# x and the bias added by VectorE instead of TensorE, and the normalized rows made by ScalarE, in the node batches of a graph layer

### What is the reference?

```python
xn = layernorm(x)
msgs = silu(concat([xn[src], edge_attr]) @ W + b)
agg = segment_sum(msgs, dst)                       # edges are sorted by dst
gnn = (agg - mean(agg)) * rsqrt(var(agg) + 1e-3) * gamma + beta
x = x + gnn + mix(xn)                              # mix: one 256x256 matrix for all nodes, + bout
xf = layernorm(x)
e = argmax(xf @ router_w.T + router_b)             # one of 32 experts per node
x = x + relu(relu(xf @ W1[e] + b1[e]) @ W2[e] + b2[e])
```

### What does the change do?

TensorE no longer adds the bias and x's rows into the mix sums by matmuls. VectorE adds the bias to x's rows in SBUF (`c_rows_bias`, one chunk ahead of the batch), and adds these rows to the sum after `c_sum`. The load of x's rows has its own semaphore and its own place, three chunks later than before. `c_norm` makes a shift, and ScalarE makes the normalized rows from scale and shift (`c_scale`).

```diff
+        def c_load_rows(sp, n, k, m=CB):
+            if later(k):
+                sp.wait_ge(S.rows_added, k)
+            sp.dma_start(c_buf.x_rows[:, 0:m, :], x_tiles[:, bass.ds(n * CB, m), :]).then_inc(S.rows_landed, 16)
 def c_mix(pe, n, k, tiles, m=CB):
-            pe.wait_ge(S.nodes_landed, k * 32 + 32)
+            pe.wait_ge(S.nodes_landed, k * 16 + 16)
...
-                pe.matmul(out_j, c_buf.bias_rows[:, :], c_buf.bias[:, :], start=True, stop=False)
-                pe.matmul(out_j, ident[:, :], c_buf.x_rows[:, j, :], start=False, stop=False)
                 for h in range(KC):
                     ins = pe.matmul(out_j, c_buf.mix_xt[:, j, h * P:(h + 1) * P], c_buf.w_mix[:, h, :],
-                                    start=False, stop=(h == KC - 1))
+                                    start=(h == 0), stop=(h == KC - 1))
+        def c_rows_bias(dve, k, m=CB):
+            dve.wait_ge(S.rows_landed, k * 16 + 16)
+            dve.tensor_tensor(c_buf.x_rows[:, 0:m, :], c_buf.x_rows[:, 0:m, :], c_buf.bias[:, None, :].to_broadcast([P, m, D]),
+                              ALU.add).then_inc(S.rows_biased, 1)
 def c_sum(dve, n, k, m=CB):
...
             ins.then_inc(S.mix_read, 1)
+            dve.wait_ge(S.mix_read, k + 1)
+            dve.wait_ge(S.rows_biased, k + 1)
+            rows = node_rows[:, bass.ds(n * CB, m), 0:D]
+            dve.tensor_tensor(rows, rows, c_buf.x_rows[:, 0:m, :], ALU.add).then_inc(S.rows_added, 1)
 def c_norm(dve, n, k, m=CB):
             c_invert(dve, k, 1, m)
             if later(k):
-                dve.wait_ge(S.turned, k * 2)
+                dve.wait_ge(S.xf_made, k)
+            dve.scalar_tensor_tensor(out=c_buf.shift[:, 0:m], in0=c_buf.moments[:, 0:m, 0], scalar=-1.0, in1=c_buf.rstd[:, 0:m],
+                                     op0=ALU.mult, op1=ALU.mult).then_inc(S.shifted, 1)
...
+        def c_scale(act, n, k, m=CB):
+            act.wait_ge(S.shifted, k + 1)
+            if later(k):
+                act.wait_ge(S.turned, k * 2)
             for j in range(m):
-                ins = dve.tensor_scalar(c_buf.xf[:, j:j + 1, :], node_rows[:, bass.ds(n * CB + j, 1), 0:D],
-                                        c_buf.moments[:, j, 0:1], c_buf.rstd[:, j:j + 1], ALU.subtract, ALU.mult)
+                ins = act.activation(c_buf.xf[:, j:j + 1, :], node_rows[:, bass.ds(n * CB + j, 1), 0:D], ACT.Identity,
+                                     bias=c_buf.shift[:, j:j + 1], scale=c_buf.rstd[:, j:j + 1])
             ins.then_inc(S.xf_made, 1)
...
 # order in the chunk loop: loads (SyncE), then VectorE, then ScalarE
+                        b = batch_at(n, 5)
+                        if b is not None:
+                            c_load_rows(sp, b + 1, b + 1, CB if b + 1 < CN - 1 else C_LAST)
...
+                        b = batch_at(n, -1)
+                        if b is not None:
+                            c_rows_bias(dve, b)
...
                     c_norm(dve, b, b)
+                    c_rows_bias(dve, b + 1, C_LAST)
                     add_blocks(NS - 2)
...
+                        b = batch_at(n, 6)
+                        if b is not None:
+                            c_scale(act, b, b)
...
                     b = CN - 2
+                    c_scale(act, b, b)
                     copy_window(NS - 1)
...
                     c_root(act, b + 1, 1, C_LAST)
+                    c_scale(act, b + 1, b + 1, C_LAST)
```

More of the change, by code:

```diff
@@ L210, in program @@
             rstd = sb("c_rstd", [P, C_LAST])
+            shift = sb("c_shift", [P, C_LAST])
             xf = sb("xf", [P, C_LAST, D])
@@ L219, in program @@
             ones = sb("ones_count", [P, P], F32R)
-            bias = sb("bias", [2 * WINDOW, D], F32R)
-            bias_rows = sb("bias_rows", [2 * WINDOW, P], F32R)
-            bias_row = sb("bias_row", [2 * WINDOW, 2])
+            bias = sb("bias", [P, D])
             ranks = sb("ranks", [P, C_LAST, EXPERTS])
@@ L257, in program @@
             nodes_landed = sem("nodes_landed")
+            rows_landed = sem("node_rows_landed")
+            rows_biased = sem("rows_biased")
+            rows_added = sem("rows_added")
             mix_summed = sem("mix_summed")
@@ L265, in program @@
             xf_made = sem("xf_made")
+            shifted = sem("shifted")
             turned = sem("nodes_turned")
@@ L360, in c_load @@
             sp.dma_start(c_buf.mix_xt[:, 0:m, :], xt_tiles[:, tiles, :]).then_inc(S.nodes_landed, 16)
-            sp.dma_start(c_buf.x_rows[:, 0:m, :], x_tiles[:, tiles, :]).then_inc(S.nodes_landed, 16)
+        def c_load_rows(sp, n, k, m=CB):
+            if later(k):
+                sp.wait_ge(S.rows_added, k)
+            sp.dma_start(c_buf.x_rows[:, 0:m, :], x_tiles[:, bass.ds(n * CB, m), :]).then_inc(S.rows_landed, 16)
         def c_mix(pe, n, k, tiles, m=CB):
-            pe.wait_ge(S.nodes_landed, k * 32 + 32)
+            pe.wait_ge(S.nodes_landed, k * 16 + 16)
             if later(k):
@@ L449, in c_moments @@
             if which == 1:
-                dve.wait_ge(S.mix_read, k + 1)
+                dve.wait_ge(S.rows_added, k + 1)
             dve.sem_inc(tick, 1)
@@ L467, in c_root @@
             act.wait_ge(S.aggregated, k * 2 + which + 1)
+            if which == 0 and later(k):
+                act.wait_ge(S.xf_made, k)
             act.activation(c_buf.rstd[:, 0:m], c_buf.moments[:, 0:m, 1], ACT.Sqrt,
@@ L621, in c_pe, with c_act @@
             c_spread(pe, k)
-        def c_act(act, k, m=CB):
+        def c_act(act, n, k, m=CB):
             c_root(act, k, 0, m)
             c_root(act, k, 1, m)
+            c_scale(act, n, k, m)
             for part in range(2):
@@ L629, in c_dve @@
         def c_dve(dve, n, k, m=CB):
+            c_rows_bias(dve, k, m)
             c_moments(dve, n, k, 0, m)
@@ L784, in _ @@
                             c_load(sp, 0, 0)
+                            c_load_rows(sp, 0, 0)
                             load_biases(sp)
@@ L1141, in make_bias @@
                         dve.tensor_copy(c_buf.ones[:, :], ones[:, :])
[L1142 to L1150, removed]
+                        link(dve.tensor_tensor(c_buf.bias[:, :], beta_rows[:, :], bout_rows[:, :], ALU.add))
                     def find_missed(c):
@@ L1578, in _ @@
                             c_load(sp, n, n + CN)
+                            c_load_rows(sp, n, n + CN)
                         c_load(sp, CN - 1, 2 * CN - 1, C_LAST)
+                        c_load_rows(sp, CN - 1, 2 * CN - 1, C_LAST)
                         sp.wait_ge(S.centred, 2 * CN)
@@ L1600, in _ @@
                         with act.Fori(0, CN - 1) as n:
-                            c_act(act, n + CN)
-                        c_act(act, 2 * CN - 1, C_LAST)
+                            c_act(act, n, n + CN)
+                        c_act(act, CN - 1, 2 * CN - 1, C_LAST)
                     @block.vector
```

### Where does the old version spend its time?

How to read it: one execution, slowest core, us unless ns; L and a number is a source line. 1 busy time by engine, 2 the same in 40 slices (tenths; PEclk the granted TensorE clock), 3 DMA queues, 4 the chain that set the end, 5 groups by cost and what they waited for, 6 DMA issues and landing times. The chain is left out here.

```text
span 1313.6 us, 19340 instructions
## 1 busy us (share of the span) xinstructions
PE 1024.3 (78%) x6238; PEld 613.9 (47%) x6238; DVE 792.7 (60%) x1985; ACT 688.8 (52%) x937; POOL 923.7 (70%) x976
## 2 busy tenths in 40 slices
PE   6837889887888898987667787877887878871872
PEld 5733444444444444444434454544554544551551
DVE  6835555555555555554455567776877677763662
ACT  5623767676776777765222444444454444410772
POOL 4047777777777777777777777777777777773575
PEclk9967999999999999999868899888999888965897
DMA  8785655556666556554465565555565655576561
GB/s 291 250 262 154 171 161 163 160 165 169 175 168 166 159 161 173 166 158 129 130 151 149 155 166 154 153 151 154 154 164 160 170 153 153 148 221 184 155 196 45
DMA packets 140193, 218.92 MB, mean 167 GB/s; under 512 B 23189, under 2 KB 108125, under 8 KB 140096
## 3 DMA queue, kind: packets, MB, share of 16 engines
q0 software_dynamic: 47344, 129.40, 34.3%
q1 hardware_dynamic: 92752, 88.32, 24.2%
HBM read 181.19 MB, written 38.41 MB: 167 GB/s over the span
## 5 line engine op out<-in xcount | busy, mean ns | idle before, releaser
L804 POOL DMA_INDIRECT msg<-y_dram,src_i x831 | 797.7, 960 | 306.9 <-issue 242.5
L1068 DVE TENSOR_TENSOR msg<-msg,banks 128x1024 f32<-128x1024 f32 x210 | 256.0, 1219 | 379.8 <-DMA msg<-y_dram,src_i 362.7
L1362 ACT ACTIVATE msg<-msg 128x1024 f32<-128x1024 f32 x210 | 222.0, 1057 | 428.7 <-DVE msg L1068 428.2
L869 PE MATMUL banks<-w_edge,attr_sb 64*128 64x256 f32 x1680 | 263.8, 436 | 203.9 <-DVE msg L1068 201.9
L869 PEld LDWEIGHTS banks<-w_edge,attr_sb 64*128 64x128 f32 x1680 | 161.6, 202 | 297.3 <-DVE msg L1068 175.1
L907 PE MATMUL banks<-node_rows 128*128 128x512 f32 x392 | 192.3, 613 | 0.0
L883 PE MATMUL banks<-msg,mask 128*32 128x256 f32 x1680 | 149.6, 432 | 0.0
L907 PEld LDWEIGHTS banks<-node_rows 128*128 128x128 f32 x392 | 70.2, 192 | 76.9 <-issue 65.7
L1362 ACT ACT_TABLE_LOAD x79 | 101.4, 1283 | 1.4
L1678 POOL DMA_INDIRECT out<-result,node x64 | 63.4, 991 | 35.3 <-DVE result L1805 18.2
L892 PE MATMUL banks<-window,place_mask 128*128 128x256 f32 x280 | 86.5, 435 | 0.0
(11 more groups left out here) (204 smaller groups left out, 1308.9 us busy)
## 6 DMA issues: line engine op xcount, KB each, us to landing
attr_sb<-in_attr SPq DMA_DIRECT2D x140, 192.0 KB, 4.2
msg<-y_dram,src_i POOLq DMA_INDIRECT x831
sorted_in<-empty_row SPq DMA_DIRECT2D x16, 650.0 KB, 6.2
slot_rows<-sorted_in SPq DMA_DIRECT2D x16, 520.0 KB, 4.2
node_rows<-xt_dram SPq DMA_DIRECT2D x49, 128.0 KB
xt_dram<-msg SPq DMA_DIRECT2D x12, 512.0 KB, 3.4
y_dram<-msg SPq DMA_DIRECT2D x12, 512.0 KB, 3.1
mix_xt<-xt_dram SPq DMA_DIRECT2D x15, 384.0 KB
```

The costliest lines, as they stand in the source:

```text
L804: pool.indirect_dma_start(msg[:, c, g, :], None, y_dram, bass.IndirectOffsetOnAxis(ap=src_i[:, n * GROUPS + g:n * GROUPS + g + 1], axis=0) ...
L869: ins = pe.matmul(banks[:, a, g * D:(g + 1) * D], attr_sb[rows, s % 2, k, g, :], w_edge[rows, :], start=True, stop=True)
L1068: dve.tensor_tensor(m, m, banks[:, 0:2, :], ALU.add).then_inc(msg_added, 1)
L1362: act.activation(msg[:, c, :, :], msg[:, c, :, :], ACT.Silu).then_inc(silu_done, 1)
```

### How fast was the old version?

| | |
|---|---|
| median of 3 runs | 1321.46 us (1320.94 to 1321.49) |
| the profiled execution | 1315.16 us, its span 1313.6 us |
| busy: TensorE, VectorE, ScalarE, GpSimd | 78%, 60%, 52%, 70% of the span |
| mean granted TensorE clock | 0.897 |
| last gather issued, last batch's slots made | 1131.8 us, 1191.5 us |

### What happened to the run time?

New time over old: 1.0057, so slower.

| | before | after |
|---|---|---|
| median of 12 runs each | 1320.14 us (1314.13 to 1322.3) | 1326.55 us (1323.04 to 1331.26) |
| ratio to before | | 1.0057, 95% interval 1.004 to 1.0074 |
| the profiled execution | 1315.16 us, span 1313.6 us | 1325.7 us, span 1324.1 us |
| GpSimd's 831 gathers, busy in all | 797.7 us, 960 ns each | 803.2 us, 967 ns each |
| from the start of the first gather to the start of the last | 1049.6 us | 1055.0 us |

A forecast was written before the change was run, and what follows sets the result against it. It took GpSimd's gathers to bound the node batches and expected change only in the tail: +1.2 + 0.2 + 1.0 + 0.3 - 1.5, about +1.2 us. It predicted 1322.6 us, range 1318 to 1327 us.

The forecast's parts named there:

- GpSimd's gathers bound the batches, and VectorE has slack: Node batches, 800 to 1150 us: GpSimd takes 954 ns per gather; VectorE keeps more than 3 us of slack per batch.
- The change touches no gather, so nothing happens in the loop: Node batches: no gather is touched and VectorE keeps its slack, so no change in time was expected there.
- The adds cost 0.9 us each per batch of three, and VectorE gets 0.9 us fuller: Per batch on VectorE: two 128x768 adds at 0.9 us each come, three xf operations go, some 0.9 us fuller.
- The tail behind the last gather grows by about 1.2 us: After the last gather, 1132 to 1191.5 us: +1.2 + 0.2 + 1.0 + 0.3 - 1.5, about +1.2 us or 0.1%.
- no longer waited 1.02 us for TensorE: Tail: c_sum waits 1.02 us for TensorE's matmuls; shorter mix groups should return 1 to 2 us.
- three Identity passes: Tail, batch before the last: xf moves from 1.05 us on VectorE to three passes of 600 ns, with a hop: +1 us.
- The strongest way to the other side: VectorE, blocked on x's rows and two more adds, falls behind; tail starts 3 to 5 us later, 1326 us; slower 0.27.

### Why was the prediction wrong?

The main cause of the slowdown is that the new VectorE adds, which read both operands from SBUF, hold up the gathers of GpSimd, the engine that bounds the node batches. A gather that starts while such an add runs ends about 0.82 us after the add, instead of after its usual 0.95 us; one that starts in the add's last 0.12 us, or within 0.04 us of its start, loses nothing. In the kernel after, 22 gathers began within a new add and together took 5.0 us longer than the median gather. In all the 831 gathers took 5.5 us more (803.2 against 797.7 us), and the stretch from the first to the last grew by 5.4 us, of 6.4 us between the medians of 1320.14 and 1326.55 us. With the adds alone the kernel took 1.0077 of before and its gathers 9.3 us more; with ScalarE's normalized rows alone 1.0004 and 0.7 us. Two idle adds per batch, whose result nothing reads, put into the kernel before, gave 1.0096 and 5.6 us; two row sums of the same length, which read one operand, 1.0042 and 0.7 us.

**GpSimd's gathers bound the batches, and VectorE has slack.** Right. GpSimd kept its 0.30 us between gathers, and VectorE still waited 33.1 us for them between 800 and 1150 us (52.1 before).

**The change touches no gather, so nothing happens in the loop.** This is the step that failed. It priced an instruction by the time of its own engine, and took the gathers' 954 ns for a constant. The runs showed a gather that lengthens with what VectorE does: 954 ns became 970 between 800 and 1150 us, up to 1.64 us for one, and the loop, where nothing was expected, grew by 5.4 us. The trace before held a sign of it: the median gather from 700 us on took 946 ns, so a mean of 954 meant that some took longer. Of the 8 over 1.05 us, 6 began within the centring of a batch and one within the making of a chunk's mask. Both read two operands in SBUF. These lines of the timeline before show one of each; the gathers at 860.33 and 861.89 us end 0.82 us after the mask and after the centring:

```profile
859.08 0.95 POOL L804 DMA_INDIRECT msg<-y_dram,src_i  x1 [0.30 <-issue]
...
860.22 0.55 DVE L1073 TENSOR_TENSOR mask<-iota,rel 128x384 f32<-128x384 f32 x1
860.33 1.26 POOL L804 DMA_INDIRECT msg<-y_dram,src_i  x1 [0.30 <-issue]
...
860.95 1.27 DVE L480 SCALAR_TENSOR_TENSOR node_rows<-acc,c_moments,gamma_rows 128x256 f32<-128x256 f32 x3
...
861.89 1.15 POOL L804 DMA_INDIRECT msg<-y_dram,src_i  x1 [0.30 <-issue]
```

**The adds cost 0.9 us each per batch of three, and VectorE gets 0.9 us fuller.** Right for each add: 0.96 us. By the prediction's own rows two adds of 0.9 us less 1.05 us of normalized rows make 0.75 us, not 0.9, but nothing hung on it.

**The tail behind the last gather grows by about 1.2 us.** About right: 63.3 against 62.6 us in the two profiles. The sum of the last batch but one no longer waited 1.02 us for TensorE, and three Identity passes took 1.58 us where 1.8 were taken. With ScalarE's part alone the tail was 64.3 us, with the adds alone 62.7; these are single profiles.

**The strongest way to the other side: VectorE falls behind the gathers, 1326 us.** The time was met, but by another mechanism: VectorE did not hold the gathers' buffers, it made the gathers themselves longer. That the range of 1318 to 1327 us, which reached up to this case, holds the measured 1326.55 us is therefore luck.

**What stays open.** The adds alone stretched the gathers more than the whole change did (9.3 against 5.5 us). In both kernels 22 gathers began within a new add, but with the adds alone they began earlier in it, and took 8.1 us above the median gather against 5.0. What an add costs thus hangs on where it falls between two gathers; that the normalized rows on VectorE shift this was not tried apart. In the profile with the two idle adds the gathers and the tail give 7 us more than before, while the medians lie 12.8 us apart, with an interval from 0.62% on; the rest is not explained.

### What carries over to other kernels?

Where the engine that bounds a stage is GpSimd issuing indirect DMAs, VectorE work is not free because VectorE has slack: count which of its instructions read two operands from SBUF, and price each of them by the gather it may hold up. An add with one operand in PSUM, as the message add that runs all through the loop, and a row sum, which has one operand, leave the gathers alone here. One operand is no safe sign, though: the `tensor_scalar` that normalizes rows, with one tile of data in SBUF and its two factors per row there too, also lengthened gathers a little (with the adds alone two that began within it took 1.06 and 1.07 us). Taking 9 matmuls per batch off TensorE, which did not bound, bought no time that any run here shows.

### What did the runs show of the hardware?

- A gather issued by GpSimd takes 0.94 to 0.95 us alone. If it starts while VectorE adds two operands from SBUF, it ends 0.81 to 0.82 us after the add: so did all 43 gathers over 1.05 us that began within such an add behind 700 us, in three kernels (the kernel after, the adds alone, the two idle adds), and the longest took 1.72 us. A gather that started before the add was not longer in the kernel after (25 of 25). Nor was one that started less than 0.04 us into the add (9 of 9 in the three kernels); the add then took 0.99 to 1.02 us itself.
- A row sum of the same length (0.95 us) leaves it at 0.94 to 0.95 us, and so does the message add, which has one operand in PSUM: behind 700 us of the kernel after, 64 gathers started within one (1.22 us) and over 0.12 us before its end, and none took over 0.95 us.
- `tensor_scalar` with its factors per row in SBUF also lengthens a gather: with the adds alone two that began within the one for the normalized rows (0.41 us each) took 1.06 and 1.07 us and ended 0.81 to 0.82 us after it.
- The granted clock fell from 0.897 to 0.871 with fewer matmuls, and the mix matmuls came to 473 ns each between 800 and 1150 us (397 before). With the clock at 0.894 and all matmuls, the two idle adds made the kernel at least as slow.
